# A graph kernel on one core: the last block row taken in two halves of its nodes, and the cells' TensorE steps half a visit later

**Profiler page.** One profiled execution on the slowest core, in us unless ns is written; L12 is line 12 of the kernel. 1 busy time (PEld: TensorE's weight loads), 2 busy tenths in 40 slices (PEclk: granted clock), 3 DMA queues, 4 the chain that ended last, 5 costly groups with the idle time before them and its releaser, 6 DMA issues.

```text
span 2599.7 us, 24487 instructions
## 1 busy us (share of the span) xinstructions
PE 2337.6 (90%) x8914; PEld 961.5 (37%) x8914; DVE 1082.8 (42%) x1282; ACT 1579.6 (61%) x1194; POOL 86.8 (3%) x174
## 2 busy tenths in 40 slices
PE   2456787899899999999999999999999999999995
PEld 0112222223344443344444434444444434444332
DVE  7899988887441012221111042211210235554235
ACT  6777777776566583866775603444444466666762
POOL 1000000000100000000000031000000020000000
PEclk9967887898899999999999999999999999999997
DMA  9999999998899999999998799766666676858981
GB/s 399 417 411 416 416 410 396 379 415 350 336 422 348 328 359 366 421 409 369 325 336 320 249 364 350 269 242 243 246 239 242 220 299 263 310 228 327 385 319 60
DMA packets 134479, 858.15 MB, mean 330 GB/s; under 512 B 30048, under 2 KB 30208, under 8 KB 30416
## 3 DMA queue, kind: packets, MB, share of 16 engines
q1 hardware_dynamic: 133584, 855.69, 84.7%
q0 software_dynamic: 768, 0.82, 0.1%
HBM read 854.36 MB, written 2.10 MB: 329 GB/s over the span
## 4 chain that ended last, share of the span: by engine, by line
PE 75%; DMA 12%; DVE 9%; ACT 3%; issue 1%; DVEq 0%; SPq 0%; POOL 0%; ACTq 0%
PE odd L618 20%; PE even L618 19%; PE even L610 14%; DMA ring<-in_adj_t 12%; DVE ring L1124 7%; PE tail L655 6%; PE mid L610 5%; PE tail L610 3%; PE odd L655 2%; PE mid L871 2%; ACT signs L939 1%; ACT signs L949 1%; PE odd L636 1%; PE mid L648 1%; PE mid L869 1%
## 5 line engine op out<-in xcount | busy, mean ns | idle before, releaser
L939 ACT ACTIVATE signs<-ring 128x2048 f16<-128x2048 f32 x512 | 960.7, 1905 | 419.7 <-PE tail L655 187.4
L1124 DVE TENSOR_TENSOR ring<-ring 128x2048 f32<-128x2048 f32 (+3 forms) x317 | 614.7, 1939 | 81.6 <-DMA ring<-in_adj_t 62.9
L618 PE MATMUL odd<-ring,X 128*128 128x512 f32 x1216 | 526.4, 593 | 0.0
L610 PE MATMUL even<-ring,X 128*64 128x512 f32 x2176 | 516.4, 614 | 3.9 <-POOL ring L575 3.6
L949 ACT ACTIVATE signs<-ring 128x2048 f16<-128x2048 f32 x256 | 488.7, 1909 | 19.2 <-issue 0.7
L618 PE MATMUL even<-ring,X 128*128 128x512 f32 x1152 | 499.0, 593 | 0.0
L618 PEld LDWEIGHTS odd<-ring,X 128*128 128x128 f32 x1216 | 230.5, 190 | 286.5 <-issue 284.5
L618 PEld LDWEIGHTS even<-ring,X 128*128 128x128 f32 x1152 | 218.1, 190 | 270.8 <-issue 269.2
L636 PE MATMUL odd<-signs,ones_h 128*32 128x512 f16 x1024 | 122.6, 480 | 192.5 <-ACT signs L939 192.4
L610 PEld LDWEIGHTS even<-ring,X 128*64 128x64 f32 x2176 | 150.2, 140 | 277.6 <-issue 277.3
L1124 DVE TENSOR_TENSOR ring<-odd,ring 64x512 f32<-64x512 f32 (+1 forms) x13 | 8.9, 688 | 501.3 <-PE odd L618 500.1
(11 more groups left out here) (164 smaller groups left out, 1127.8 us busy)
## 6 DMA issues: line engine op xcount, KB each, us to landing
ring<-in_adj_t SPq DMA_DIRECT2D x812, 1024.0 KB, 8.1
X<-in_x SPq DMA_DIRECT2D x8, 256.0 KB, 7.5
out_y<-X SPq DMA_DIRECT2D x7, 256.0 KB, 9.0
out_y<-X SPq DMA_DIRECT2D x2, 128.0 KB, 2.0
bias_state<-in_bhhe POOLq DMA_DIRECT2D x1, 96.0 KB, 6.4
bias_state<-in_bhhn POOLq DMA_DIRECT2D x1, 96.0 KB, 7.6
ring<-in_bihe POOLq DMA_DIRECT2D x1, 64.0 KB, 6.0
ring<-in_bihn POOLq DMA_DIRECT2D x1, 64.0 KB, 7.1
```

Source lines behind the costliest of these rows:

```text
L610: last = nc.tensor.matmul(into[h * D:h * D + D, :], X[:, k_tile + kk, c:c + D], src[:, kk, h * HALF:h * HALF + HALF], start=first and kk = ...
L618: last = nc.tensor.matmul(into[:, h * HALF:h * HALF + HALF], X[:, k_tile + kk, :], src[:, kk, h * HALF:h * HALF + HALF], start=first and k ...
L939: nc.scalar.activation(signs[:, (SIGN_NO[t] - 1) % SIGN_SLOTS, :, :], ring[:, SLOT[t], :, :], ACT.Sign)\
L1124: return do(*operands)
```

**Timings so far.**

| what | before |
| --- | --- |
| time, median of 3 | 2600.2 us |
| the profiled execution: time / span | 2601.81 us / 2599.7 us |
| TensorE busy over the span | 2337.6 us (90%) |
| TensorE busy, 2100 to 2150 us, at granted clock 0.90 | 44.42 us of 50 |
| TensorE busy, 2250 to 2300 us, at granted clock 0.97 | 45.09 us of 50 |
| TensorE busy, 2400 to 2450 us, at granted clock 1.00 | 50.00 us of 50 |
| DMA in 2400 to 2450 us: busy share, GB/s | 0.92, 360 |
| DMA in 2500 to 2550 us: busy share, GB/s | 0.86, 333 |
| products of one visit of the last sweep (32 records) / its signs (16), clock 1.00 | 7.09 us / 3.63 us |
| scores / transposes / gates of one whole cell on TensorE, clock 1.00 | 2.7 us / 1.1 us / 8.6 us |
| TensorE busy, 2550 to 2575 and 2575 to 2600 us | 18.01 and 2.42 us of 25 |

**Computes.**

```python
# layer 2 (third)
h = relu((adj + I) @ x @ W.T + b);  x = LN(x + h / (norm(h) + 1e-7))
# layer 3 (fourth): A is adj without its diagonal d
hw = x @ W_gat
h_plus, h_minus = (A > 0) @ hw, (A < 0) @ hw          # signs of A
e_plus, e_minus = leaky_relu([h_plus, h_minus] @ a), leaky_relu([h_minus, h_plus] @ a)
att = softmax over each row of where(A > 0, e_plus, where(A < 0, e_minus, -9e15))
edge_support = (att * A) @ hw                          # att has at most 3 values in a row, so A @ hw is enough
edge = gru([(A > 0) @ x, (A < 0) @ x], x, ...)
node = gru(edge_support, x, ...)
out = LN(x + d * edge + d * node)
```

**Patch.**

- The last row is visited twice: for its first 512 nodes, then for its last 512. A tile then holds four blocks of 128 in k instead of two, by 512 nodes; it is loaded with two transfers in pieces of 2 KB, and one visit covers two block columns. Bytes and matmuls stay as many. The even blocks in k are summed on the lower 64 partitions, the odd ones on the upper 64; the scores add the two by a stacked weight (stack_g).
- The first half's cell becomes an eighth woven cell (CELL_AT 33); the last half's stands alone behind the visits.
- In the very last visit two of the four products come after the signs, and the last row's end on VectorE does the signs first.
- cell_inputs moves from between products and signs of the visit behind the scores to behind its signs; cell_gates moves to between products and signs of the next visit. ScalarE's copies and functions follow.
- X is cleared behind the fix of the second diagonal block, not of the first; the test for negative entries comes one visit later.
- The eviction that follows the chain of row 7 in the fourth sweep is done inside that chain, where VectorE waits for a square root.

```diff
-LAST_ROWS = [(3, (2, 1, 3, 0)), ... (7, (0, 1, 2, 3, 4, 5, 6, 7))]
-CELL_AT = [5, 8, 11, 14, 17, 22, 29]
+LAST_ROWS = [(3, (2, 1, 3, 0), None), ... (7, (0, 6, 2, 4), 0), (7, (6, 0, 2, 4), 1)]
+CELL_AT = [5, 8, 11, 14, 17, 22, 29, 33]
...
+                        at = (vis.row * ROWS + vis.col) * Q + q * KK
+                        for j in range(KK):
+                            sp.dma_start(tile_view(ring[:, s, :, :], vis)[:, j * KK:j * KK + KK, :],
+                                         adj[at + j].rearrange("p (k i) -> p k i", k=KK)
+                                         [:, :, vis.half * HALF:vis.half * HALF + HALF]).then_inc(loaded[s], 16)
...
             for vis in IN_SWEEP[5]:
-                if vis.row == vis.col:
-                    fix(vis)
-                    if not cleared:
...
+                fix(vis)
+                if (vis.row, vis.col) == (0, 0):
+                    pool.wait_ge(pe_used, PE_NO[END4])
+                    pool.wait_ge(x_made[3], ROWS)
+                    nc.gpsimd.memset(X[:, :, 0:D], 0.0).then_inc(x0_cleared, 1)
...
+            def product_half(src, k_tile, into, first):
+                for kk in range(Q):
+                    h = kk % 2
+                    last = nc.tensor.matmul(into[h * D:h * D + D, :], X[:, k_tile + kk, D:2 * D], src[:, kk, :],
+                                            start=first and kk < 2, stop=False, skip_group_check=True)
...
+            def product_half_signs(src, k_tile, into, first):
+                for kk in range(Q):
+                    last = nc.tensor.matmul(into[:, 0:HALF], H[:, k_tile + kk, :], src[:, kk, :],
+                                            start=first and kk == 0, stop=False, skip_group_check=True)
...
+                    ahead = Q if vis.n < len(VISITS) - 1 else Q // 2
...
+                    for q in range(ahead):
+                        last_product(vis, p, q, first)
                     for u, at in enumerate(CELL_AT):
-                        if done == at:
-                            cell_inputs(u)
+                        if done == at + 1:
+                            cell_gates(u)
...
+                        last_sign_product(vis, p, q, first)
+                    for q in range(ahead, Q):
+                        last_product(vis, p, q, first)
                     done += 1
...
                     for u, at in enumerate(CELL_AT):
                         if done == at + 1:
-                            cell_gates(u)
+                            cell_inputs(u)
...
-            cell_scores(ROWS - 1)
-            cell_scores(ROWS)
-            cell_inputs(ROWS - 1)
-            cell_gates(ROWS - 1)
-            cell_inputs(ROWS)
-            cell_gates(ROWS)
+            cell_scores(LAST_CELL)
+            cell_inputs(LAST_CELL)
+            cell_gates(LAST_CELL)
...
+                        for u, at in enumerate(CELL_AT):
+                            if (done, q) == (at + 1, 1):
+                                cell_turned(u)
+                            if (done, q) == (at + 2, 0):
+                                cell_tanh(u)
...
-                if vis.kind == "alone":
+                if vis.kind == "alone" and vis.n - 1 != ENDS[4, 7]:
                     evict_alone(vis)
...
+                    chain(4, 7, lambda: evict_alone(VISITS[ENDS[4, 7] + 1]))
...
+                if p < LAST_CELL:
+                    keep_left()
+                    keep_last_signs()
                 else:
+                    keep_last_signs()
+                    keep_left()
```

More of the change, by code:

```diff
@@ L38 @@
 KEPT_FROM = 4
[L45 to L52, removed]
-CELL_AT = [5, 8, 11, 14, 17, 22, 29]
+Visit = namedtuple("Visit", "n sweep row col kind layer half")
+LAST_ROWS = [(3, (2, 1, 3, 0), None), (0, (0,), None), (2, (2, 1, 0), None), (1, (1, 0), None),
+             (4, (0, 1, 2, 3, 4), None), (5, (0, 1, 2, 3, 4, 5), None), (6, (0, 1, 2, 3, 4, 5, 6), None),
+             (7, (0, 6, 2, 4), 0), (7, (6, 0, 2, 4), 1)]
+CELLS = [(p, (half or 0) * (G // 2), G if half != 0 else G // 2) for p, (_, _, half) in enumerate(LAST_ROWS)]
+LAST_CELL = len(CELLS) - 1
+CELL_AT = [5, 8, 11, 14, 17, 22, 29, 33]
 FIRST_ALONE = [(5, 7), (4, 6), (4, 7)]
@@ L61, in order_of_visits, with visit @@
     out = []
-    def visit(sweep, row, col, kind, layer=None):
-        out.append(Visit(len(out), sweep, row, col, kind, layer))
+    def visit(sweep, row, col, kind, layer=None, half=None):
+        out.append(Visit(len(out), sweep, row, col, kind, layer, half))
     for r in range(ROWS):
@@ L106, in order_of_visits @@
             visit(4, r, c, "pair")
-    for r, cols in LAST_ROWS:
+    for r, cols, half in LAST_ROWS:
         for c in cols:
-            visit(5, r, c, "last", 3)
+            visit(5, r, c, "last" if half is None else "half", 3, half)
     return out
@@ L154, in kept_tiles, with diagonal_blocks @@
     return [(visit_at(1, r, col) * Q + q, r) for r in rows for q in range(Q)]
+def diagonal_blocks(v, q):
+    if v.half is not None:
+        return [(kk, kk * P) for kk in range(Q)] if (v.col, q) == (v.row - 1, Q // 2 + v.half) else []
+    return [(kk, (q * KK + kk) * P) for kk in range(KK)] if v.row == v.col else []
 def number_tiles():
@@ L190, in number_tiles @@
             free_from[s] = until[t]
-            fills[s] += 1
+            fills[s] += 1 if v.half is None else KK
             fill[t] = fills[s]
@@ L198, in number_tiles @@
                 act_no[t] = len(act_no) + 1
-            if v.row == v.col and v.layer in (2, 3):
+            if v.layer in (2, 3) and diagonal_blocks(v, q):
                 fix_no[t] = len(fix_no) + 1
@@ L242 @@
 SIGNS_IN_1 = ROWS * ROWS * Q
-SIGN_ROWS = [(4, r) for r in range(6, -1, -1)] + [(5, r) for r, _ in LAST_ROWS]
-EXTRA_AFTER = FIRST_OF[5] + len(LAST_ROWS[0][1]) - 1
+SIGN_ROWS = [(4, r) for r in range(6, -1, -1)] + [(5, p) for p in range(len(LAST_ROWS))]
+EXTRA_AFTER = FIRST_OF[5] + len(LAST_ROWS[0][1]) + len(LAST_ROWS[1][1]) - 1
 def build(nc, adj, x_in, diag_in, w0, w2t, b2, wg, wgt, a_gat, wihe, whhe, bihe, bhhe, wihn, whhn, bihn, bhhn, out):
@@ L340, in build, with tile_view, sums_home @@
         last_signs = (odd, tail)
[L341 to L346, removed]
+        neg_sums, neg_counts, neg_signs = even[:, 0:HALF], mid[:, HALF:SB], odd
+        turned_neg_cnt = even[:, 0:G]
+        def tile_view(buffer, vis):
+            if vis.half is None:
+                return buffer
+            return buffer.rearrange("p k i -> p (k i)").rearrange("p (k i) -> p k i", k=Q)
+        def sums_home(p):
+            return PT[:, LAST_ROWS[0 if p == LAST_CELL else p][0], :]
         loaded = [sem(f"loaded{s}") for s in range(SLOTS)]
@@ L462, in load @@
                     held[s] = t
-                    sp.dma_start(ring[:, s, :, :],
-                                 adj[(vis.row * ROWS + vis.col) * Q + q].rearrange("p (k i) -> p k i", k=KK))\
-                        .then_inc(loaded[s], 16)
+                    if vis.half is None:
+                        sp.dma_start(ring[:, s, :, :],
+                                     adj[(vis.row * ROWS + vis.col) * Q + q].rearrange("p (k i) -> p k i", k=KK))\
+                            .then_inc(loaded[s], 16)
+                    else:
+                        at = (vis.row * ROWS + vis.col) * Q + q * KK
[3 more added lines that the diff above has]
+                                         [:, :, vis.half * HALF:vis.half * HALF + HALF]).then_inc(loaded[s], 16)
             for vis in VISITS[:EXTRA_AFTER + 1]:
@@ L567, in fix @@
                     t = vis.n * Q + q
+                    if t not in FIX_NO:
+                        continue
                     pool.wait_ge(loaded[SLOT[t]], 16 * FILL[t])
-                    for kk in range(KK):
-                        at = (q * KK + kk) * P
-                        sub = ring[:, SLOT[t], kk, at:at + P]
+                    for kk, at in diagonal_blocks(vis, q):
+                        sub = tile_view(ring[:, SLOT[t], :, :], vis)[:, kk, at:at + P]
                         if vis.layer == 2:
@@ L806, in extra @@
                 pe.wait_ge(x_made[3], ROWS)
-                pe.wait_ge(sp_made, SIGN_ROWS.index((4, 0)) + 1)
+                pe.wait_ge(left_read, 1)
+                pe.wait_ge(lo_copied, SIGN_ROWS.index((5, 0)) + 1)
+                pe.wait_ge(sp_made, SIGN_ROWS.index((5, 0)) + 1)
                 pe.wait_ge(alone_evicted, len(ALONE))
@@ L833, in cell_scores @@
                 r = LAST_ROWS[p][0]
-                into = cell_bank(u)
-                pe.wait_ge(sp_made, len(SIGN_ROWS) - ROWS + 1 + u)
-                if u and cell_bank(u) is cell_bank(u - 1):
+                pe.wait_ge(sp_made, SIGN_ROWS.index((5, p)) + 1)
+                pe.wait_ge(left_read, p + 1)
+                if u:
                     pe.wait_ge(gates_read, gates_before(u))
-                elif u:
-                    pe.wait_ge(sp_made, len(SIGN_ROWS) + 1)
-                    pe.wait_ge(left_read, ROWS)
                 else:
```

(107 more changed lines are left out.)

34 lines of the change are left out of this document (14 added, 20 removed).

**Estimate beforehand.** TensorE was taken to bound the last sweep, VectorE's chain the end. Savings of 22 us (waits and clock), 2.5 (eviction) and 16.5 (end), minus 6 (half cell), gave 35 us: 2565 us expected, between 2554 and 2580 us.

**Outcome.** Change in run time: -0.31%.

The changed kernel took 2590.1 us (median of 8 runs, 2585.91 to 2594.93), the kernel before in the same comparison 2599.4 us (median of 8). The ratio is 0.9969 with a 95% interval of 0.9956 to 0.9983: faster by some 8 us, where I had forecast 35. The profiled spans are 2592.8 us and 2599.7 us; the profiled execution of the changed kernel was the longest of its eight.

A forecast was written before the change was run, and what follows sets the result against it.

The forecast's parts named there:

- 11.9 us of waiting: Last sweep's visits: the transposes' seven waits for the softmax, none over 3.8 us, would shrink to next to nothing.
- 20 us less: Forecast for the stretch from the last sweep's first signs to the scores of cell 6, counted from 0.
- The wait for POOL: TensorE's 3.6 us wait in the last sweep's visits would go, since the clearing follows the second fix.
- The clock behind the waits: Last sweep: products after the wait for POOL, 9.73 instead of 7.09 us, and about 4 us after other waits, would recover.
- the 17.8 us of waits: TensorE's waits in the last sweep's visits: 11.9 us for the softmax, 3.6 us for POOL, 2.3 us before a gate.
- The later place itself: Transposes half a visit later, behind 3.63 us of signs, would leave next to nothing of 11.9 us of softmax waits.
- The end: From the last matmul to the span's end: 48.3 us would become about 32 us, 16 to 17 us less.
- The eviction inside the chain of the fourth sweep: Fourth sweep: it would take most of a 3.5 us wait, say 2.5 us.
- The half cell in the visits: Last sweep: the other half's scores, transposes and gates, half of 12.4 us, would add 6 us to the visits.
- The other side: Last row waits for loads in 2 KB pieces, near 240 GB/s: some 40 us cost, end at 2605 us; slower had 0.03.

**Why the prediction was wrong.**

**The main cause.** The change moved the transposes half a visit later so that the softmax would be ready for them, and I counted 11.9 us of waiting as gone, since no wait was longer than 3.8 us and 3.63 us of signs now lie in between. That step took the softmax's end as fixed. It is not: the change moved the gates as well, so that they start 6.7 to 10.6 us later behind their cell's scores than before, and with the gates the GRU and the variance that follow on VectorE. ScalarE takes the root of that variance, then makes the four sign tiles of the next visit, then takes the exponential of the next cell's softmax, in this order. In the kernel before, the variance was ready 0.2 to 1.9 us ahead of the root in the close cells; in the changed kernel ScalarE waited 3.5 to 3.9 us for it, and the next softmax ended 12.7 to 13.9 us behind the variance. So the delay came round to the next cell's transposes: four of them, in the cells that follow every three visits, waited 9.6 us in all, a new wait in place of the one that was removed. From the first signs of the last sweep to the scores of the last whole cell the kernel took 397.4 us, against 396.4 before, where I had forecast 20 us less.

The loop of gates, GRU, variance, signs, softmax and transposes is what counts there. From one cell's transposes to the next went 47.3 to 48.8 us in the changed kernel, waits and slow products included, though three visits and one cell hold only 44 us of TensorE work (three visits of 10.6 us at full clock, and 12.4 us of one cell's scores, transposes and gates). Two runs show it from either side. Taking three VectorE operations of 0.7 us out of every cell (the update of one of its two GRUs), with all places and distances kept, brought that distance to 43.9 to 44.9 us and left 1.1 us of the waits within the visits; the kernel took 2573.6 us, 0.9913 of the time before (0.9886 to 0.9940) against 0.9969 with the change. Putting the cells four visits apart left 0.7 us, and the kernel took 2580.3 us. That the loop runs through VectorE's variance is shown by the first of these runs; that ScalarE's signs and exponential are its next part is read from the timelines, and no run moved them alone.

**The wait for POOL.** I counted 3.6 us of it, and 2.6 us of low clock behind, as removed since the clearing of X now follows the second fix. The clearing had delayed nobody: it was done by 2089.8 us, and the next tile to be fixed still had to wait for its load. The time was TensorE's own reading of the flag for negative entries and its branch, and the change moved that one visit on, to the place before the first cell's scores. With the stacked weight made earlier the wait stayed at 3.9 us under another releaser's name; when TensorE did not read the flag it was gone, and that visit took 13.2 us from signs to signs instead of 22.1. The step that failed was to take the releaser in the profile as the cause without looking when that engine had finished.

**The clock behind the waits.** I counted some 6 to 7 us for the lower clock after waits as going away with them (with the 17.8 us of waits that makes 24 us, of which the sum took 22). The observation was right, and the conclusion hung on the two steps above. With the change the products behind the waits of cells 1 to 3 took 8.9, 8.8 and 8.5 us instead of 7.09, since a visit's products now follow the transposes. The granted clock was 0.93 from 2150 to 2200 us, a mean of 1.2 and 2.4 GHz; with the three VectorE operations left out it was 1.00 there, and the same products took 7.09 us.

**The later place itself** is worth less than forecast at the change's spacing: with the old places alone put back the kernel took 2597.1 us, a ratio higher by 0.0014, some 4 us, and that is at the edge of what these intervals tell. With four visits between cells it is worth 5 to 8 us (2588.5 against 2580.3 us).

**What held.** The end was forecast at about 32 us, down from 48.3, and measured 31.7. The eviction inside the chain of the fourth sweep was put at 2.5 us; 2.0 us came in the profiled execution, and 0.5 to 2.0 us in six other kernels in which TensorE has the same program up to there, though the wait of 3.5 us and 2.5 us more near it (another short wait and slow products) went away: 3.1 us of waits for fixed diagonal blocks took their place. The half cell in the visits was put at 6 us, and its own steps took 6.7 us in the trace; the stretch from the last whole cell's scores to the last matmul grew by 7.9 us, as 2.0 us of waits for late half tiles came in, a wait of 1.7 us went, and some 0.9 us more is spread over the visits.

**The other side** that I named, loads in pieces of 2 KB, was no large cost: TensorE's waits for late tiles came to those 2.0 us, of which 0.7 us was for a load itself and 1.3 us for the fix behind one.

The Trainium skill says in "Perfetto Trace Analysis", section "Optimization Strategies", that where the matmul engine waits for another, that other engine on the critical path is to be optimized. The trace agrees: 2.3 us less of VectorE's work in each cell gave some 14 us, while moving TensorE's own steps gave 4.

**What to carry to other kernels.**

Before a wait is counted as gone because its consumer moves later, follow the producer back: if the producer's work depends on the previous round of the same consumer, the delay travels round and only the length of the loop against the distance between rounds counts. Compare the distance from one round to the next with the busy work in it: in the changed kernel it was 47 to 49 us against 44. The kernel before held the warning not in that distance, which was 45.6 to 49.4 us there for other reasons, but in a margin: the variance came only 0.2 to 1.9 us before ScalarE needed it, and the change put off the gates by 6.7 us and more. So follow also what the moved step feeds, through every engine that works in a fixed order, and look how early its results arrive. And read a named releaser as a guess: look when that engine ended its work, and whether the waiting engine has a register load or a branch at that place.

**What the runs showed of the hardware.**

- Reading one value into a register and branching on it held TensorE for 3.5 to 3.9 us between two matmuls, with 2.6 to 5 us of low clock behind it; with both left out the wait was gone. On VectorE gaps of 6.4 to 8.2 us stand at the same place in the program, though no run took its reading out. None of it appears as busy time.
- Short waits were followed by the lower clock in some executions and not in others, and their length alone does not tell which: behind a wait of 1.85 us the products took 7.09 us with the change and 8.78 us with the stacked weight made first, behind one of 2.00 us 8.78 us in both; a wait of 2.93 us, with cells four apart and the old places, was followed by signs at full clock (3.62 us).
- Loads in pieces of 2 KB moved less than loads in pieces of 8 KB at a nearly full DMA share, in one stretch of each kernel; each stretch also holds part of a cell's store. The first line is the kernel before, the second the change, both from the last row; columns are the stretch, its length, the busy time of TensorE, its weight loads, VectorE, ScalarE and POOL, the granted clock, the DMA share and GB/s.

```profile
2517.00:2545.00 28.00, 28.00 (x129) 9.86 (x128) 0.00 (x0) 20.55 (x11) 3.04 (x8) 1.00 0.94 370
```

```profile
2513.00:2545.00 32.00, 30.02 (x145) 12.46 (x142) 7.98 (x24) 24.10 (x16) 2.15 (x4) 1.00 0.99 351
```

Per unit of share that is 355 GB/s with the small pieces against 394 with the large ones. The Trainium skill says in "Perfetto Trace Analysis", section "DMA Optimizations", that larger transfers use the memory better, naming the step from 2 KB to 8 KB as one; the trace agrees in direction, with 11% between them.
